# Pick table filled in six VectorE jobs, queries' table cleared by GpSimd, prologue planned at half clock, all jobs in a newly searched order

**Profile.** The page is one execution under the profiler, slowest core; times in us unless marked ns, Lnnn a source line. Parts: engine busy times, 40 slices in busy tenths (PEclk is TensorE's granted clock), DMA queues, the critical chain, the costliest instruction groups (busy, mean ns, idle before and its releaser), DMA issues.

```text
span 258.1 us, 6869 instructions; the slowest of 8 cores (256.6 to 258.1 us)
## 1 busy us (share of the span) xinstructions
PE 243.1 (94%) x2367; PEld 160.2 (62%) x2367; DVE 183.2 (71%) x506; ACT 161.6 (63%) x297; POOL 66.2 (26%) x197
## 2 busy tenths in 40 slices
PE   7998999999999897899999999999999999997976
PEld 4795776665657657665665454455466569866754
DVE  7659888889955449898888988947455456637562
ACT  2572685665767846577988767586776846351553
POOL 4148432212311304231332121113303212014230
PEclk9999999999999999999999999999999999999999
DMA  4693055100000000000210000310000000000000
GB/s 136 146 285 128 3 156 129 39 3 3 0 4 3 0 3 0 0 3 1 82 46 0 3 0 3 94 32 3 3 3 0 3 0 3 0 3 1 4 0 20
DMA packets 9767, 8.64 MB, mean 33 GB/s; under 512 B 2189, under 2 KB 9351, under 8 KB 9607
## 3 DMA queue, kind: packets, MB, share of 16 engines
q1 hardware_dynamic: 9111, 7.66, 10.9%
q10 hardware_dynamic: 624, 0.54, 0.6%
HBM read 6.26 MB, written 1.94 MB: 32 GB/s over the span
## 4 chain that ended last, share of the span: by engine, by line
PE 76%; DVE 14%; ACT 5%; issue 4%; POOL 1%; DVEq 0%; POOLq 0%
PE psum L1150 13%; PE psum L1119 11%; PE psum L1047 7%; PE psum L1082 6%; DVE mx L1649 5%; PE psum L1171 3%; PE psum L1146 3%; PE psum L999 3%; PE psum L1074 3%; PE psum L1188 3%; PE psum L1291 3%; PE psum L1098 3%; PE psum L1078 2%; PE psum L1251 2%; PE psum L1014 2%
## 5 line engine op out<-in xcount | busy, mean ns | idle before, releaser
L1649 DVE TENSOR_REDUCE mx<-psum 128x1 f32<-128x512 f32 (+5 forms) x176 | 94.8, 584 | 20.0 <-PE psum L1074 7.1
L1483 ACT ACTIVATE E<-psum 128x1024 f32<-128x1024 f32 (+1 forms) x72 | 68.6, 977 | 21.0 <-PE psum L1119 15.1
L1119 PE MATMUL psum<-q_stack,k_stack 100*128 100x256 bf16 (+1 forms) x224 | 34.5, 265 | 0.8 <-ACT q_stack L1471 0.7
L1150 PE MATMUL psum<-E,v_self 128*9 128x256 f32 (+1 forms) x448 | 32.9, 366 | 0.1
L1951 POOL TENSOR_TENSOR rs<-mv,nhalf 128x1 f32<-128x1 f32 x34 | 18.9, 558 | 40.8 <-DVE mv L1609 40.5
L1082 PE MATMUL psum<-k_stack,q_stack 100*128 100x512 bf16 (+3 forms) x96 | 28.4, 327 | 0.6
L1969 POOL TENSOR_SCALAR nm<-mx 128x8 bf16<-128x8 f32 x28 | 6.8, 244 | 78.0 <-DVE mx L1649 61.5
L1119 PEld LDWEIGHTS psum<-q_stack,k_stack 100*128 100x128 bf16 x224 | 20.9, 97 | 7.5 <-issue 1.7
L1471 ACT COPY q_stack<-psum 4x512 bf16<-4x512 bf16 x28 | 16.0, 571 | 13.0 <-PE psum L1098 12.7
L1251 PE MATMUL psum<-identb 128*128 128x256 bf16 x146 | 22.2, 294 | 0.0
L1251 PEld LDWEIGHTS psum<-identb 128*128 128x128 bf16 x146 | 15.3, 107 | 3.8 <-issue 0.8
(11 more groups left out here) (223 smaller groups left out, 467.0 us busy)
## 6 DMA issues: line engine op xcount, KB each, us to landing
wset<-in_weights SPq DMA_DIRECT2D x1, 1664.0 KB, 15.5
q_stack<-q_scratch SPq DMA_DIRECT2D x6, 192.0 KB, 3.3
bc<-in_bc SPq DMA_DIRECT2D x1, 960.0 KB, 9.3
wset<-in_weights SPq DMA_DIRECT2D x1, 832.0 KB, 6.8
q_scratch<-parts SPq DMA_DIRECT2D x3, 192.0 KB, 2.1
q_scratch<-parts SPq DMA_DIRECT2D x3, 128.0 KB, 1.8
k_stack<-k_scratch SPq DMA_DIRECT2D x2, 192.0 KB, 5.6
x<-in_x SPq DMA_DIRECT2D x2, 128.0 KB, 3.9
```

Source lines behind the costliest of these rows:

```text
L1119: mm = pe.matmul(ps[:, j * HT:j * HT + HT - q0], k, q, start=True, stop=not masked)
L1150: mm = pe.matmul(o, v, e[:, j, 0:HT - q0], start=first, stop=last, tile_position=(0, KB * j), skip_group_check=True)
L1483: r = act.activation(e[:, :, 0:m], ps.rearrange("p (j t) -> p j t", j=4)[:, :, 0:m], ACT.Exp)
L1649: dve.tensor_reduce(o, src, AX.X, ALU.max).then_inc(frees(job), 1)
```

**Timings so far.**

| | before |
|---|---|
| median of 3 runs | 260.21 us (259.68 to 260.91) |
| the profiled execution's own time | 259.85 us |
| its span (slowest core; all cores 256.6 to 258.1) | 258.1 us |
| granted TensorE clock, all cores | 1.000 |
| busy: TensorE / VectorE / ScalarE / GpSimd | 243.1 / 183.2 / 161.6 / 66.2 us |
| chain that ended last, by engine | TensorE 76%, VectorE 14%, ScalarE 5%, issue 4%, GpSimd 1% |

**Reference program.**

```python
def _layernorm(x, g, b): ...        # over the last axis, eps 1e-5

def block0(x, context):             # 16 heads of 8, causal over x, all of the context
    qkv = (_ln(x, g1, be1) @ w_qkv + b_qkv).reshape(b, t, 3, h, dh)
    ckv = (context @ w_ckv + b_ckv).reshape(b, s, 2, h, dh)
    k = concat([qkv[:, :, 1], ckv[:, :, 0]], axis=1); v = concat([qkv[:, :, 2], ckv[:, :, 1]], axis=1)
    att = softmax(mask(q k^T / sqrt(dh))) v
    ...                             # norms, residual, MLP of width 512 with GELU

def block1(x, context):
    x = attention(ln(x), ln(x), Wq1, Wkv1, Wo1, bo1) + x
    x = attention(ln(x), context, Wq2, Wkv2, Wo2, bo2) + x
    return geglu_ff(ln(x), Wff1, bff1, Wff2, bff2) + x

def block2(x, y):                   # one head; each attention_block ends in a norm of out + its input
    x = layernorm(attention_block(x, x, ...) + x, g_d, b_d)
    x = layernorm(attention_block(x, y, ...) + x, g_d, b_d)
    return layernorm(gelu(gelu(x @ f0_w + f0_b) @ f1_w + f1_b) + x, g_d, b_d)

def block3(left, right):            # one head
    return softmax((left @ Wq) (right @ Wk)^T / sqrt(128)) (right @ Wv) + left

out = block3(block2(block1(block0(x, ctx), ctx), ctx), ctx)
```

**Modification.** The table's fill is split: each of the three terms of each side is a job of its own (six jobs of VectorE in place of two), so that the plan can put other jobs between them. The clearing of the queries' table goes from VectorE to GpSimd, with a semaphore for each side. In the plan TensorE's jobs cost twice as much until `COLD_UNTIL`, now 6.5 us, the fillers are counted in another way, one of the four first fillers goes, and some planned durations and load times differ. `AHEAD`, and with it the order of all jobs on all engines, is new; the arithmetic is the same.

```diff
--- before.py
+++ after.py
@@ -168,7 +168,7 @@
 TABLE_OF = {"ST": "exp", "scale": "exp", "gate": "exp", "hid": "gelu", "Sd": "exp", "h1": "gelu", "h2": "gelu",
             "to_gelu": "gelu", "to_exp": "exp"}
 
-BEGIN = {"PE": 1.95, "ACT": 4.45, "DVE": 0.8, "POOL": 1.9, "SP": 2.7}
+BEGIN = {"PE": 1.95, "ACT": 4.45, "DVE": 1.1, "POOL": 1.9, "SP": 2.7}
 
 AFTER = {"PE": 0.203, "ACT": 0.15, "DVE": 0.135, "POOL": 0.06, "SP": 0.07}
 SELF_WAIT = {"ACT": 0.13, "DVE": 0.115, "POOL": 0.05}
@@ -178,9 +178,9 @@
 WINDOW = 3.42
 DENSITY = 0.46
 LAST_DENSITY = 0.62
-ALL_FILLED_UNTIL = 12.0
-COLD_UNTIL = 8.0
-FIRST_FILL = 4
+ALL_FILLED_UNTIL = 10.0
+COLD_UNTIL = 6.5
+FIRST_FILL = 3
 
 
 def small_tiles(job):
@@ -195,96 +195,98 @@
 
 
 AHEAD = {
...
 }
 
 
@@ -307,7 +309,7 @@
     jobs = {}
 
     def mm(n, count=1, fp32=True):
-        return ("PE", count * (0.0025 + n / (592 if fp32 else 2400)))
+        return ("PE", 0.01 + count * (0.0025 + n / (592 if fp32 else 2400)))
 
     def act(n, count=1, columns=0):
 
@@ -354,7 +356,8 @@
             add(("mid", *key), None, [("ACT", 0.10 + n / 1000), ("DVE", 0.077 + n / 960)] if key in CAST_BY_ACT else [then("DVE", 0.08 + n / 1920, 0.077 + n / 960)], [key])
             for g in range(GROUPS):
                 copy = [act(2 * HT)] if key[0] == "q" else [("ACT", 2 * (0.245 + 2 * n / 1200))] if key in COPIED_BY_ACT or (*key, g) in COPIED_BY_ACT else [("DVE", 2 * (0.19 + 2 * n / 960))]
-                add(("sel", *key, g), "R", [mm(n, 6, False)] + copy, [("mid", *key), ("sels", "kq"[key[0] == "q"]), ("head_cols",)])
+                add(("sel", *key, g), "R", [mm(n, 6, False)] + copy, [("mid", *key), *(("sels", "kq"[key[0] == "q"], term) for term in range(3)),
+                                                                     ("head_cols",)])
             return None
         add(("mid", *key), None, [then("DVE", 0.08 + n / 1920, 0.077 + n / 960), ("SP", 1.5)], [key], 2.2)
         add(("stk", *key), None, [("SP", 0.9)],
@@ -363,7 +366,7 @@
         return ("stk", *key)
 
 
-    for name, there in (("rows", 3.0), ("x0", 3.1), ("ctx", 5.0), ("x1", 7.0), ("w0", 6.0), ("w1", 7.4), ("mask", 8.0),
+    for name, there in (("rows", 3.0), ("x0", 3.1), ("ctx", 5.5), ("x1", 6.8), ("w0", 6.0), ("w1", 7.4), ("mask", 8.0),
                         ("bc0", 8.5)):
         add(("load", name), None, [("LOAD_" + name, there)], [])
     add(("later",), None, [("SP", 1.4)], [("mid", "k", CAUSAL, 0), ("mid", "kc", 0)], 16.0)
@@ -373,8 +376,9 @@
     add(("ident32",), None, [("DVE", 0.5)], [])
     add(("vxzero",), None, [("POOL", 0.6)], [("nm", 0)])
     for side in "qk":
-        add(("pzero", side), None, [("DVE", 0.65)], [])
-        add(("sels", side), None, [("DVE", 1.0)], [("pzero", side)])
+        add(("pzero", side), None, [("DVE" if side == "k" else "POOL", 1.1)], [])
+        for term, time in enumerate((0.72, 0.5, 0.27)):
+            add(("sels", side, term), None, [("DVE", time)], [("pzero", side)])
     for key, time, after in ((("k", CAUSAL, 1), 4.8, ("sel", "kc", 0, 0)), (("kc", 1), 2.95, ("nm", 0))):
         add(("ones", *key), None, [("POOL", time)], [after])
     for i, after in ((HALVES * CAUSAL + 1, ("sel", "kc", 0, 0)), (HALVES * SELF + 1, ("nm", 2)),
@@ -594,7 +598,7 @@
                                    - TABLE_STAY * (o[1] == "ACT" and TABLE_OF.get(o[2][0], table) != table))
         bank, stages, _, lag = jobs[j]
         ready.pop((j, i))
-        clock[e] = start + stages[i][1]
+        clock[e] = start + stages[i][1] * (2 if e == "PE" and start < COLD_UNTIL else 1)
         if e == "PE":
             tiled = small_tiles(j)
             if bank:
@@ -648,12 +652,12 @@
             since = clock if early and job[0] != "ST" else max(clock, since)
             room = start - since
             if start < ALL_FILLED_UNTIL:
-                room = (room + 0.4) / (2 if start < COLD_UNTIL else 1) if room > 0.1 else 0.0
+                room = room / (2 if start < COLD_UNTIL else 1) + 0.06
             elif room > 0.12:
                 room = 0.85 * (room - 0.05)
             if room > 0.1:
                 gaps.append([since, start, max(1, int(room / FILLER)), job, PAIRED[0] if early and job[0] != "ST" else unit, 0])
-        clock = start + cost
+        clock = start + cost * (2 if start < COLD_UNTIL else 1)
 
     def area(a, b):
         total = sum(share * max(0.0, min(b, s + c) - max(a, s)) for s, c, share in spans)
@@ -838,7 +842,7 @@
         picks_begun = sem("picks_begun")
         q_bias_ready = sem("q_bias_ready")
         head_cols = sem("head_cols")
-        picks_cleared = sem("picks_cleared")
+        picks_cleared = {side: sem("picks_cleared_" + side) for side in "qk"}
         first_fill = sem("first_fill")
         picks_set = {side: sem("picks_set_" + side) for side in "qk"}
         probs_cleared = sem("probs_cleared")
@@ -1699,17 +1703,17 @@
                     dve.tensor_reduce(ident32[:, :], identb.rearrange("p (b m) -> p m b", m=KB), AX.X, ALU.max)\
                        .then_inc(picks_begun, 1)
             elif what == "pzero":
-                dve.memset(picks[job[1]][:].bitcast(F32), 0.0).then_inc(picks_cleared, 1)
+                dve.memset(picks[job[1]][:].bitcast(F32), 0.0).then_inc(picks_cleared[job[1]], 1)
             elif what == "sels":
-                side = job[1]
+                _, side, term = job
                 dve.wait_ge(consts, 5)
-                dve.wait_ge(picks_cleared, nth[("DVE", ("pzero", side))])
-                for term, slots in enumerate(Q_SLOTS if side == "q" else K_SLOTS):
-                    rows_of = picks[side][:, term, :, 2 * NEG:STACK]\
-                        .rearrange("p pair (par r k) -> p pair par k r", par=2, k=TERMS)[:, :, :, slots, :]
-                    n = rows_of.shape[3]
-                    dve.tensor_copy(rows_of, identb.rearrange("p (pair par k r) -> p pair par k r", par=2, k=1, r=DH)
-                                    .to_broadcast([P, PAIRS, 2, n, DH])).then_inc(picks_set[side], 1)
+                dve.wait_ge(picks_cleared[side], 1)
+                rows_of = picks[side][:, term, :, 2 * NEG:STACK]\
+                    .rearrange("p pair (par r k) -> p pair par k r", par=2, k=TERMS)
+                rows_of = rows_of[:, :, :, (Q_SLOTS if side == "q" else K_SLOTS)[term], :]
+                which = identb.rearrange("p (pair par k r) -> p pair par k r", par=2, k=1, r=DH)
+                dve.tensor_copy(rows_of, which.to_broadcast([P, PAIRS, 2, rows_of.shape[3], DH]))\
+                   .then_inc(picks_set[side], 1)
             elif what == "mask":
                 dve.wait_ge(mask_loaded, 16)
                 dve.tensor_copy(maskb[:, :], maskf[:, :]).then_inc(mask_ready, 1)
@@ -1900,6 +1904,8 @@
                 for ones in (v_self[:, :, :, :, DH:DH + 1], vc_a[:, :, :, DH:DH + 1], vc_b[:, :, :, DH:DH + 1]):
                     pool.memset(ones, 1.0).then_inc(v_ones, 1)
                 pool.wait_ge(v_ones, 3)
+            elif what == "pzero":
+                pool.memset(picks[job[1]][:].bitcast(F32), 0.0).then_inc(picks_cleared[job[1]], 1)
             elif what == "vxzero":
                 for a in "cd":
                     pool.memset(vx[a][:, 1, :], 0.0).then_inc(vx_cleared, 1)
```

More of the change, by code:

```diff
@@ L197 @@
 AHEAD = {
[14 rows of a table removed]
[L212 to L216, removed]
[4 rows of a table removed]
@@ L221 @@
[L221 to L230, removed]
@@ L231 @@
-    ("head_cols",): 36.5, ("hid", 0): 1135, ("hid", 1): -1988.25, ("hid", 2): -421.25, ("hid", 3): -2.5,
[3 rows of a table removed]
[L235 to L243, removed]
@@ L244 @@
-    ("mom", 4, 3): -56.75, ("mom", 5, 0): -162.75, ("mom", 5, 1): -32.25, ("mom", 5, 2): -39.25, ("mom", 5, 3): -76,
-    ("mom", 6, 0): -723.5, ("mom", 6, 1): -608, ("mom", 7, 0): 110.5, ("mom", 7, 1): -10, ("mom", 8, 0): 100.25,
-    ("mom", 8, 1): -123.25, ("mom", 9, 0): -12.25, ("mom", 9, 1): -2.75, ("nm", 0): 2280.25, ("nm", 11): -1.75,
[3 rows of a table removed]
-    ("nm", 8): 798, ("nm", 9): 2971.75, ("nma", 10): 18, ("nma", 8): -5.5, ("nma", 9): 345.75,
-    ("ones", "k", 0, 1): 34.5, ("ones", "kc", 1): -2, ("out", 0): 440.5, ("out", 1): 88.25, ("out", 10): 43.25,
@@ L252 @@
[L252 to L256, removed]
[4 rows of a table removed]
@@ L261 @@
-    ("rstd", 0, 1): 2.5, ("rstd", 0, 2): 1.75, ("rstd", 0, 3): -41.5, ("rstd", 1, 0): -10.5, ("rstd", 1, 1): 1,
-    ("rstd", 1, 2): -559.75, ("rstd", 1, 3): -77.5, ("rstd", 10, 1): 2.25, ("rstd", 2, 0): -2.25, ("rstd", 2, 1): 69,
-    ("rstd", 2, 2): -323.25, ("rstd", 3, 0): 30.75, ("rstd", 3, 1): -187.75, ("rstd", 3, 3): -32.5,
-    ("rstd", 4, 0): -316, ("rstd", 4, 1): 34.5, ("rstd", 4, 2): 87.25, ("rstd", 4, 3): -95.5, ("rstd", 5, 0): -6,
-    ("rstd", 5, 1): 1, ("rstd", 5, 3): -84.5, ("rstd", 6, 0): 3.25, ("rstd", 6, 1): -127.75, ("rstd", 7, 1): -564.25,
@@ L266 @@
-    ("rstd", 8, 0): -13.75, ("rstd", 8, 1): -8.5, ("rstd", 9, 0): 36, ("rstd", 9, 1): 439.25, ("scale", 12): -43.25,
```

(64 more changed lines are left out.)

**Effect.** Slower: a run takes 1.5% more time than it did.

The kernel got slower: 263.9 us (263.61 to 265.1), against 260.12 us of the kernel before beside it (its four executions); ratio 1.0151, 95% interval 1.0111 to 1.019. The prediction was 258.5 us, with 256.0 to 261.3 us as its range.

A forecast was written before the change was run, and what follows sets the result against it. The prediction took TensorE to bound the kernel nearly everywhere, with VectorE setting when it gets real work in the prologue. Sum: 260.2 - 1.0 (prologue) - 0.7 (new order) = 258.5 us, range 256.0 to 261.3 us.

The forecast's parts named there:

- The step that failed is the one on the new order: All engines' job order: may close some of TensorE's 3.96 us idle from 80 to 120 us, or open gaps; 0.7 us gain.
- the 1.7 us counted as gain: Whole kernel: 1.0 us from the prologue and 0.7 us from TensorE's idle time at 80 to 120 us.
- The step on GpSimd's clear: Prologue: moving the queries' table clear to GpSimd takes 1.06 us off the chain; the clear takes at most 3.0 us there.
- this holdup: Prologue: GpSimd's clear, ending by about 5.9 us, could hold up the layer norm's powers, at 5.35 us in before.
- The step on the fillers: Prologue, before the projection: fewer planned fillers than the five taking 1.07 us let it start up to 1.07 us earlier.
- the prologue 1.0 us earlier: Prologue: clear and fillers together offer 2.1 us; arrival of weights and x's second half limits the gain to 1.0 us.
- The step on the middle: Middle, 80 to 120 us: the new order closes 0.7 us of TensorE's 3.96 us idle time.
- The other side: Middle gives up 2.0 us and the prologue's 1.0 us is lost behind loads: 262.2 us; slower by over 0.5%: chance 0.19.

**Why the prediction was wrong.**

**Main cause, not foreseen.** The kernel took 263.9 us, 1.5% more than before, where 258.5 us was forecast. The step that failed is the one on the new order. The prediction read it off TensorE's idle time from 80 to 120 us alone, counted 0.7 us of that as gain, and put the other gaps that, as it said, an order may open at nothing in its sum, without a reason. It didn't ask which transfers the order had room for. In the kernel before, the keys of the second half of the tokens, sent out to DRAM and loaded back (a bounce), had 6.65 to 7.35 us from their issue to their first use, and the later of their two loads landed 4.2 to 6.8 us after its own issue, on three of eight cores only 0.2 us ahead of the use. In the new order TensorE is ready for them after 4.05 us on the slowest core, and they land 6.5 us after their issue. TensorE stood idle for 2.94 us at about 44 us, and then worked at the lower clock level (0.50), which cost another 1.36 us: on the three cores where the clock fell, the stretch behind the wait took 5.96 or 5.97 us, on all others 4.60 us. A second bounce, of the second layer's context keys, whose queries are loaded only at 171.75 us, is issued 0.87 us behind the keys, as it was in before. With this second bounce held back and nothing else changed, the keys landed within 3.9 to 5.0 us and the kernel took 261.09 instead of 263.9 us, ratio to before 1.0022 (0.9991 to 1.0052); that is most of the loss. That the smaller room brought it on is read from the traces; no run gave the room back with the second bounce in place.

The Trainium skill, "TensorE: Matmul & The Clock Gate", section "HAM oscillation — how this bites in real kernels", says that a wait for a DMA can throttle TensorE again, so that the work behind it starts slow. The trace agrees on three cores, where waits of 2.94, 1.72 and 1.77 us were followed by clock 0.50, and not on a fourth, where one of 2.02 us wasn't.

**The slowest core counts.** The sum was drawn from one core's rows. By themselves cores 2 and 4, which didn't wait, end where the best of before end (256.5 us, 256.6 us), so even there none of the 1.7 us counted as gain came. The loss is that in the profiled execution five of eight cores waited for the keys, three of them with the clock's fall, and the last of them ends the run.

**The step on GpSimd's clear.** The prediction had 1.06 us leave the chain of work that ended last when the clearing of the queries' table moves from VectorE to GpSimd. It left VectorE, and came back on GpSimd: the powers for the layer norm run there, behind the clear (1.10 us in the new order, less than the 3.0 us allowed for it) and two small clears that took 0.73 us each in the chain. The first transpose came 0.42 us earlier (5.92 instead of 6.34 us). With this one move made in the old order the clear took 2.30 us, the first transpose came 0.16 us earlier, and the kernel took 260.27 us, ratio 0.998 (0.9954 to 1.0007). The prediction named this holdup as possible and then didn't subtract it.

**The step on the fillers.** The prediction expected fewer filler matmuls ahead of the first projection of x, and up to 1.07 us from that, the time of the five of before on the core whose rows it read; on five of the eight cores of before they took only 0.71 us. The new order has more: eleven ahead of the second transpose of the prologue, in 2.53 us on core 0 and in 1.37 us on core 2, and the projection starts at 10.26 and 8.95 us, against 8.53 and 7.96 us on two cores of before. So the start of the projection moved later, where the prediction had counted the prologue 1.0 us earlier. Four fillers there instead of eleven gained nothing while TensorE went on to wait for the keys (264.17 us), and about 1.1 us with the second bounce held back as well (259.94 against 261.09 us).

**The step on the middle.** The prediction counted 0.7 us of gain from TensorE's idle time from 80 to 120 us. This idle time did fall, by more than that, but it bought no time, as idle time came back elsewhere. On a core that didn't wait (core 2), against a core of before (core 0), TensorE's idle time from 80 to 120 us fell from 4.08 to 1.47 us, from 10 to 24 us it rose from 0.84 to 2.11 us and from 120 to 220 us from 1.65 to 2.86 us; over the whole span it is 15.4 us after 15.8 us. A gap that closes in one stretch isn't a gain until the others are added up.

**The other side.** The strongest way to a slower kernel, named as 262.2 us, was a middle that gives up 2.0 us. The direction came true by another mechanism and 1.7 us further: the middle gave up nothing, and the time went ahead of it.

**What to carry to other kernels.**

A new static order has to be read for the room that it leaves between the issue of each transfer and its first use, and this room held against the longest landing on any core, not the median: here 4.05 to 5.8 us of room met landings of 4.0 to 6.5 us. A transfer that nobody needs soon is better not issued right behind one on which an engine is about to wait: held back here, it gave back 2.8 of 3.8 us. Work moved off a busy engine leaves a chain only if the engine that takes it isn't in the same chain.

**What the runs showed of the hardware that was not expected.**

GpSimd's and VectorE's jobs stretch each other. GpSimd's clear of 128x1200 took 1.10 us in the new order, where it starts ahead of VectorE's copies of the picks, and 2.30 us in the old order with only this clear moved, where it starts behind them; clears of 128x1 that took 0.10 us in before took up to 0.79 us in the new order, and the largest copy of the picks 1.28 us, where a copy of the same shape later on this core took 0.78 us:

```profile
1.96 1.10 POOL L1908 MEMSET picks_q<- 128x1200 f32 x1
2.46 1.28 DVE L1715 COPY picks_k<-identb 128x384 bf16<-128x384 bf16 x1
3.00 0.79 POOL L1893 MEMSET own_head<- 128x1 f32 x1
```

(timeline of after, core 0). The Trainium skill, "SBUF — State Buffer", section "Who interferes with whom", says that GpSimd and VectorE take turns at a shared pair of ports when VectorE copies in a mode that uses both, and that the later one waits for the whole instruction. The trace agrees in the times, though no row shows the copy's mode: the copy that starts during the clear lasts longer by 0.5 us, and the small clear behind it ends at 3.79 us, with the copy (3.74 us).

In the prologue matmuls of the same shape run at two speeds, and cores of one execution differ in when they change over: the eleven fillers took 2.53 us on core 0 and 1.37 us on core 2, though the granted clock reads 1.00 in that stretch on both. This goes with up to 2.2 us between cores at ScalarE's first copy of the attention's sums: the four cores on which the fillers took 2.53 us come to it at 41.61 to 42.22 us, the four on which they took 1.37 or 1.38 us at 40.00 to 40.30 us.
